# Vector program cut into segments behind the gathered rows, indices made one head ahead, one accumulator per head

**Trace summary.** How to read it: one execution, slowest core, us unless ns; L and a number is a source line. 1 busy time by engine, 2 the same in 40 slices (tenths; PEclk the granted TensorE clock), 3 DMA queues, 4 the chain that set the end, 5 groups by cost and what they waited for, 6 DMA issues and landing times.

```text
span 2727.5 us, 38932 instructions
## 1 busy us (share of the span) xinstructions
PE 1938.7 (71%) x9094; PEld 1441.5 (53%) x9094; DVE 2130.5 (78%) x8152; ACT 1375.4 (50%) x3060; POOL 2021.7 (74%) x2056
## 2 busy tenths in 40 slices
PE   7677778777878888888645566656656677666676
PEld 5455556555656666666533444444444455454554
DVE  5888878878888888888777777777777777787774
ACT  5566566656566666666543333343333443444433
POOL 2777777777777777777777777777777777777774
PEclk8577777767777878888667777777878787788878
DMA  3333433333333343433333333333333333333332
GB/s 91 107 118 117 120 117 103 116 118 119 116 111 111 117 120 115 118 104 103 102 104 105 103 105 103 104 105 102 104 103 105 104 104 106 104 103 104 106 105 65
DMA packets 105737, 292.39 MB, mean 107 GB/s; under 512 B 33488, under 2 KB 37200, under 8 KB 103376
## 3 DMA queue, kind: packets, MB, share of 16 engines
q0 software_dynamic: 98304, 268.57, 34.0%
q1 hardware_dynamic: 6960, 21.59, 2.4%
q10 hardware_dynamic: 288, 0.28, 0.0%
HBM read 289.25 MB, written 1.05 MB: 106 GB/s over the span
## 4 chain that ended last, share of the span: by engine, by line
POOL 48%; issue 24%; PE 11%; DVE 6%; DMA 6%; ACT 4%; POOLq 1%; DVEq 0%; ACTq 0%; PEldq 0%
POOL rows L358 48%; DMA rows<-kv,idx 5%; PE p_c L837 3%; PE p_o L874 2%; PE p_x L799 1%; DVE acc_odd L1160 1%; PE p_s L863 1%; PE p_c L767 1%; DVE acc L1160 1%; PE p_s L830 1%; ACT pt L442 1%; PE p_s L831 0%; DVE max_half L1258 0%; DVE v L1115 0%; ACT k_t L448 0%
## 5 line engine op out<-in xcount | busy, mean ns | idle before, releaser
L358 POOL DMA_INDIRECT rows<-kv,idx x2048 | 2001.4, 977 | 652.7 <-issue 614.0
L874 PE MATMUL p_o<-pt,v 128*128 128x128 f32 x2560 | 504.2, 366 | 214.5 <-ACT pt L442 214.3
L1160 DVE SCALAR_TENSOR_TENSOR acc<-rows,wgt,acc 128x256 f32<-128x256 f32 x896 | 430.2, 480 | 222.5 <-DMA rows<-kv,idx 175.5
L1160 DVE SCALAR_TENSOR_TENSOR acc_odd<-rows,wgt,acc_odd 128x256 f32<-128x256 f32 x896 | 429.1, 479 | 216.0 <-DMA rows<-kv,idx 214.3
L874 PEld LDWEIGHTS p_o<-pt,v 128*128 128x128 f32 x2560 | 453.4, 269 | 265.6 <-ACT pt L442 265.6
L799 PE MATMUL p_x<-cst,prob 128*128 128x128 f32 x1280 | 268.6, 367 | 214.9 <-ACT prob L487 204.5
L863 PE MATMUL p_s<-k_t,q_t 128*128 128x512 f32 x640 | 389.4, 748 | 29.0 <-PE p_o L874 18.1
L442 ACT ACTIVATE pt<-p_x 128x512 f32<-128x512 f32 x560 | 317.9, 594 | 118.4 <-PE p_x L799 114.3
L799 PEld LDWEIGHTS p_x<-cst,prob 128*128 128x128 f32 x1280 | 213.1, 193 | 234.1 <-issue 132.5
L837 PEld LDWEIGHTS p_c<-k_t,pt 128*128 128x128 f32 x1920 | 306.8, 242 | 28.5 <-ACT pt L442 19.7
L837 PE MATMUL p_c<-k_t,pt 128*128 128x32 f32 x1920 | 301.0, 313 | 8.3 <-ACT pt L442 8.0
(11 more groups left out here) (180 smaller groups left out, 2774.4 us busy)
## 6 DMA issues: line engine op xcount, KB each, us to landing
rows<-kv,idx POOLq DMA_INDIRECT x2048, 2.8
v<-adj SPq DMA_DIRECT2D x16, 1024.0 KB, 5.0
out<-x SPq DMA_DIRECT2D x16, 64.0 KB
x<-x SPq DMA_DIRECT2D x2, 384.0 KB, 4.7
rows<-wqpk SPq DMA_DIRECT2D x1, 512.0 KB, 9.8
rows<-keys SPq DMA_DIRECT2D x1, 512.0 KB, 11.6
wq_s<-wq SPq DMA_DIRECT2D x1, 512.0 KB, 11.5
wo_s<-wo SPq DMA_DIRECT2D x1, 512.0 KB, 12.8
```

The lines of the kernel that those rows point to most:

```text
L358: nc.gpsimd.indirect_dma_start(out=rows[:, k, :], out_offset=None, in_=kv, in_offset=bass.IndirectOffsetOnAxis(ap=idx[:, h, k:k + 1], axis=0),
L874: blocks(prob, 4 * chunks, lambda m, block_t: nc.tensor.matmul(p_o[:, 0:P], v[:, m, h % MH, :], block_t, start=(m == 0), stop=(m == 4 * ch ...
L1160: ins = nc.vector.scalar_tensor_tensor(to, rows[:, k, :], wgt[:, h, k:k + 1], to, ALU.mult, ALU.add)
```

**Starting point.**

| what | before |
|---|---|
| median time, 3 runs | 2721.82 us |
| the profiled execution's own time | 2729.51 us |
| its span | 2727.5 us |
| TensorE busy | 1938.7 us (71%) |
| VectorE (DVE) busy | 2130.5 us (78%) |
| ScalarE (ACT) busy | 1375.4 us (50%) |
| GpSimd (POOL) busy | 2021.7 us (74%) |
| mean granted TensorE clock | 0.772 |
| DMA, mean over the span | 107 GB/s |

**Reference program.**

```python
x = x + gnn(layernorm(x), adj, W, a, gamma, beta)        # 4 heads, softmax over 2048 neighbours
# second layer, per head h and token n:
q = layernorm(x) @ Wq * DIM ** -0.5
sim = einsum('pbnhd,pkhd->pbnhk', q_pk, pk_keys)         # 2 halves x 128 keys
scores, idx = top_k(sim, 16)                             # of each half
score = scores[0][..., :, None] + scores[1][..., None, :]
index = idx[0][..., :, None] + idx[1][..., None, :] * 128
final, pk_idx = top_k(score.reshape(..., 256), 16)
w, ind = softmax(final), take_along_axis(index, pk_idx) + h * 128 ** 2
k = einsum('bnhk,bnhkd->bnhd', w, keys_table[ind])       # 16 rows of 128 values
v = einsum('bnhk,bnhkd->bnhd', w, values_table[ind])
x = x + causal_attention(q, k, v) @ Wo
```

**Change tried.** The search and the index computation are cut into small functions. In head h the search is still that of head h+2, but the index computation (match, pick, sum, end) is now that of head h+1 and lies between rows 5 and 8; before, it was that of head h+2 and lay behind row 10. `acc_odd` goes: ScalarE starts one sum from row 0, and VectorE adds rows 1 to 15 to it one behind the other. The ScalarE program of a head puts the copies for head h+2 and the start of the sum last; before, the copies sat inside the attention's copies.

```diff
-        acc_odd = sb("acc_odd", [P, 2, 2 * D])
@@ ScalarE
-            def start_sums(t, h):
+            def start_sum(t, h):
...
-                for k, to in ((0, acc[:, h % 2, :]), (1, acc_odd[:, h % 2, :])):
-                    act.wait_ge(row_in[k], nth(t, h) * 16)
-                    nc.scalar.activation(to, rows[:, k, :], ACT.Copy, scale=wgt[:, w, k:k + 1]).then_inc(started, 1)
+                act.wait_ge(row_in[0], nth(t, h) * 16)
+                nc.scalar.activation(acc[:, h % 2, :], rows[:, 0, :], ACT.Copy, scale=wgt[:, w, 0:1]).then_inc(started, 1)
...
-            weights(0, 1)
-            start_sums(0, 0)
+            start_sum(0, 0)
...
                     if first or h > 1:
-                        attend_copies(t, h - 2, chunks_of(first, h - 2), None if norm_now else between)
+                        attend_copies(t, h - 2, chunks_of(first, h - 2))
+                    if h < pieces:
+                        graph_exp(t, h)
+                    if h + 1 < pieces or pieces == MH:
+                        graph_relu(t, h + 1, (0, 1))
                     if norm_now:
                         sqrt_step()
-                    if h < pieces:
-                        graph_exp(t, h)
-                    if choose:
-                        weights(t, h + 2)
-                    if h + 1 < pieces or pieces == MH:
-                        graph_relu(t, h + 1, (0, 1))
+                    if h < MH - 1 or nxt:
+                        weights(t, h + 1)
...
                         take_sim(t, (h + 3) // 2)
+                    if choose:
+                        choice_copies(t, h + 2)
                     if h < MH - 1 or nxt:
-                        start_sums(t, h + 1)
+                        start_sum(t, h + 1)
@@ VectorE
             def combine(t, h, rows_now):
 
+                to = acc[:, h % 2, :]
                 for k in rows_now:
-                    to = acc_odd[:, h % 2, :] if k % 2 else acc[:, h % 2, :]
                     dve.wait_ge(row_in[k], nth(t, h) * 16)
-                    if k == 2:
-                        dve.wait_ge(started, nth(t, h, 2, 1))
-                    elif k > 3:
-                        dve.wait_ge(*done[k % 2])
+                    if k == 1:
+                        dve.wait_ge(started, nth(t, h))
+                    else:
+                        dve.wait_ge(*done[0])
...
             def combine_end(t, h):
-                even = acc[:, h % 2, :]
-                dve.wait_ge(*done[1])
-                nc.vector.tensor_tensor(even, even, acc_odd[:, h % 2, :], ALU.add).then_inc(acc_ready, 1)
+                dve.wait_ge(*done[0])
+                dve.sem_inc(acc_ready, 1)
...
             choose_a(0, 1)
-            choose_b(0, 1)
...
+                    combine(t, h, (1,))
                     if first or h > 2:
                         add_head(t, h - 3, chunks_of(first, h - 3))
...
-                    combine(t, h, range(2, 4))
+                    combine(t, h, (2,))
...
-                    if h < 6 or nxt:
-                        choose_a(t, h + 2, fill=True)
-                    else:
-                        combine(t, h, range(4, 8))
+                    if choose:
+                        choose_first(t, h + 2)
+                    combine(t, h, (3,))
+                    if choose:
+                        choose_place(h + 2, 0)
+                    combine(t, h, (4,))
+                    if choose:
+                        choose_place(h + 2, 1)
+                    combine(t, h, (5,))
+                    if follow:
+                        index_match(t, h + 1)
+                    combine(t, h, (6,))
+                    if follow:
+                        index_pick(t, h + 1)
+                    combine(t, h, (7,))
+                    if follow:
+                        index_sum(t, h + 1)
+                    combine(t, h, (8,))
+                    if follow:
+                        index_end(t, h + 1)
+                    if choose:
+                        choose_second(h + 2, 0)
+                        choose_second(h + 2, 1)
+                    combine(t, h, (9,))
                     if h < pieces:
-                        graph_piece(t, h, (2, 3))
...
+                        graph_piece(t, h, (2,))
+                    combine(t, h, (10,))
+                    if h < pieces:
+                        graph_piece(t, h, (3,))
...
+                    combine(t, h, (11,))
+                    if choose:
+                        choose_place_second(h + 2, 0)
+                        choose_place_second(h + 2, 1)
+                    if masks:
+                        mask_quarter(g, int(h < GH), 0)
+                    combine(t, h, (12,))
+                    if choose:
+                        choose_pairs(h + 2)
...
+                    combine(t, h, (13,))
+                    if choose:
+                        choose_top(h + 2)
...
+                    combine(t, h, (14,))
+                    if choose:
+                        choose_low(t, h + 2)
...
-                    elif h < 6 or nxt:
-                        choose_b(t, h + 2, fill=True)
-                    else:
-                        combine(t, h, range(11, 15))
                     combine(t, h, (15,))
                     combine_end(t, h)
```

More of the change, by code:

```diff
@@ L488, in attend_exp, with attend_copies @@
                                          accum_out=psum_row[:, b, i:i + 1]).then_inc(aexp_ready, 1 if chunks > 1 else 2)
-            def attend_copies(t, h, chunks, between=None):
+            def attend_copies(t, h, chunks):
                 for g in range(chunks):
                     take_x()
-                    if g == min(2, chunks) - 1 and between:
-                        between()
                 act.wait_ge(ot_ready, nth(t, h))
@@ L1147, in front_b @@
                 norm_apply(xn2[:], x1[:, t, :]).then_inc(xn2_ready, 1)
-            done = [None, None]
+            done = [None]
             def combine(t, h, rows_now):
+                to = acc[:, h % 2, :]
                 for k in rows_now:
-                    to = acc_odd[:, h % 2, :] if k % 2 else acc[:, h % 2, :]
                     dve.wait_ge(row_in[k], nth(t, h) * 16)
-                    if k == 2:
-                        dve.wait_ge(started, nth(t, h, 2, 1))
-                    elif k > 3:
-                        dve.wait_ge(*done[k % 2])
+                    if k == 1:
+                        dve.wait_ge(started, nth(t, h))
+                    else:
+                        dve.wait_ge(*done[0])
                     ins = nc.vector.scalar_tensor_tensor(to, rows[:, k, :], wgt[:, h, k:k + 1], to, ALU.mult, ALU.add)
@@ L1162, in combine, with halves_of, choose_first @@
                         ins.then_inc(row_free, 1)
-                        done[1] = (row_free, nth(t, h, RING_PARTS, k // 4) + RING_PARTS)
+                        done[0] = (row_free, nth(t, h, RING_PARTS, k // 4) + RING_PARTS)
                     else:
-                        done[k % 2] = (dve_step, mark(ins))
+                        done[0] = (dve_step, mark(ins))
             def combine_end(t, h):
-                even = acc[:, h % 2, :]
-                dve.wait_ge(*done[1])
-                nc.vector.tensor_tensor(even, even, acc_odd[:, h % 2, :], ALU.add).then_inc(acc_ready, 1)
[L1172 to L1179, removed]
+                dve.wait_ge(*done[0])
+                dve.sem_inc(acc_ready, 1)
+            value, index = best[:, 0], best[:, 1]
+            found = [[None, None] for _ in range(3)]
+            paired = [None]
+            def halves_of(h):
+                return [sim[:, (h // 2) % 2, h % 2, half, :] for half in range(2)]
+            def choose_first(t, h):
                 if h % 2 == 0:
@@ L1183, in choose_a @@
                 dve.nop(nofuse=True)
-                s = [sim[:, (h // 2) % 2, h % 2, half, :] for half in range(2)]
-                value, index = best[:, 0], best[:, 1]
-                m = [mark(nc.vector.max(value[:, f, 0:8], s[f])) for f in range(2)]
+                s = halves_of(h)
                 for f in range(2):
-                    dve.wait_ge(dve_step, m[f])
-                    mark(nc.vector.max_index(besti[:, f, 0:8], value[:, f, 0:8], s[f]))
-                m = [mark(nc.vector.match_replace(rest[:, f, :], value[:, f, 0:8], s[f], LOWEST)) for f in range(2)]
@@ L1191, in choose_a, with choose_place @@
[L1191 to L1197, removed]
+                    found[0][f] = mark(nc.vector.max(value[:, f, 0:8], s[f]))
+            def choose_place(h, f):
+                s = halves_of(h)
+                dve.wait_ge(dve_step, found[0][f])
+                mark(nc.vector.max_index(besti[:, f, 0:8], value[:, f, 0:8], s[f]))
+                found[1][f] = mark(nc.vector.match_replace(rest[:, f, :], value[:, f, 0:8], s[f], LOWEST))
@@ L1198, in choose_a, with choose_second, choose_place_second, choose_pairs @@
+            def choose_second(h, f):
```

(100 more changed lines are left out.)

5 lines of the change are left out of this document (removed).

**Estimate beforehand.** GpSimd was taken to bound the kernel: 2048 gathers times 1.25 us is 2560 us, plus 73 us before, 29 us behind and about 60 us of longer gathers; minus 12 us, the forecast was 2710 us, range 2695 to 2725.

**After the run.** The edit cost 0.71% of the run time.

The changed kernel takes 2740.72 us (median of 4 runs, 2736.63 to 2744.62), the kernel before 2721.73 us (4 runs, 2721.03 to 2723.03). The ratio is 1.0071, with a 95% interval of 1.0053 to 1.0088: 19.0 us slower.

A forecast was written before the change was run, and what follows sets the result against it.

The forecast's parts named there:

- GpSimd bounds the kernel: Whole kernel: GpSimd issues 2048 gathers, usually 0.95 us plus 0.30 us of issue, hardly ever waiting for indices or ring places.
- about 60 us: Rest of the span, put down to gathers over 0.95 us: about 40 us in the first half, 15 us in the second.
- Gathers that begin during a row sum are the long ones: Several long gathers begin while VectorE is in a row sum; sums starting as rows land leave gathers at 0.95 us.
- small segments bring fewer of them: Small segments behind each row let VectorE start more sums at the landing, most in the first half.
- The forecast gain of 12 us: A quarter of the 55 us of long gathers was expected to go, mostly in the first half: minus 12 us.
- The slack of the indices: Indices behind row 8: sums start at 8.4 us, rows and segments 8.5, copies up to 1.7; ready 18.6 of 20.3 us.
- The strongest way to the other side: Late sums in heads 0, 1, 5, 6 of eight tiles: about 1 us wait each, no shorter gathers, 2740 us; slower 0.15.
- The addition of two sums goes: At the kernel's end, the only place VectorE's order pays directly, the addition of two sums (0.42 us) goes.

**Why the prediction was wrong.**

The forecast was 2710 us (2695 to 2725), faster; the measured time is 2740.72 us, slower by 19.0 us. The cause has two parts, which overlap a little. GpSimd, which never waited for indices before, now waits for them in the first half, because ScalarE starts the sums behind more work and the indices are only one head ahead. And gathers get long where VectorE runs a row sum, an index product (one of two elementwise steps that pick the indices) and a row sum back to back. With ScalarE's start of the sum put ahead of the copies alone, the changed kernel took 2727.59 us; with pieces of the search put behind the index products alone, 2729.86 us; with both, 2720.51 us, where the kernel before took 2723.6 to 2723.7 us beside them. So the first edit takes off 15.1 of the 19.0 us, the second 12.8, and both 22.1. That shows these two orders, ScalarE's and VectorE's, to be the main cause.

1. GpSimd bounds the kernel. Right: it issues 2048 gathers nearly without a pause, 2001.4 us of gathers and 624.0 us of idle before, 2000.5 and 632.2 us after. Span follows their sum. The rest of "about 60 us" is a loose sum: it is 65.5 us, of which 55.8 are what the gathers take over 0.95 us each, and some 10 us come from a pause that is 0.305 us in the mean and not 0.30.

2. Gathers that begin during a row sum are the long ones, and small segments bring fewer of them. The first half of this step is right: in the trace of before, 306 gathers that began in a row sum took 1.065 us in the mean, 60 that began in an index product 1.201 us, and the other 1682 took 0.953 us (worked out from the timeline; the last 0.08 us of a sum or a product are left out). The Trainium skill, page "SBUF — State Buffer", section "Who interferes with whom", says that a VectorE instruction with two inputs in SBUF contends with a GpSimd instruction that reads SBUF; the trace agrees, with 1.065 and 1.201 us against 0.953. The forecast gain of 12 us, most of it in the first half, failed. In the second half gathers took 4.7 us less, and only 80 began in a row sum, 114 before. In the first half they took 3.7 us more: there VectorE is behind, rows have long landed, and each segment runs into the next row sum with no gap. The number that began in a row sum rose there from 192 to 212, and their mean from 1.067 to 1.140 us, since a sum, an index product and a sum held many of them: of 28 gathers of 1.5 to 1.73 us, against one before, 24 are in the first half. So the step was wrong on the number of collisions where VectorE is behind, and left out how long a collision of three instructions lasts.

3. The slack of the indices: those of the next head, made behind row 8, were to be ready 18.6 us after a head's first gather, with the next head's first gather due at 20.3 us, "that holds, barely". This step failed, and it is what turned the sign. It took as its late case a head whose first row sum on VectorE begins 8.4 us after the first gather. But the trace of before holds one that begins 13.4 us after it (head 1 of tile 2; ScalarE's own start is 12.4 us after it), which cost nothing there, since the indices for the next head had been ready 16.6 us before they were used. The step's own terms give 23.6 us for that head, over 20.3. In the changed kernel its first row sum came 16.3 us after the first gather, as ScalarE had the copies right in front of the start; with their table load of 1.28 us they took 2.7 us, where the prediction had at most 1.7. The indices were ready 23.8 us after the first gather, and GpSimd waited 4.33 us. With the sum started ahead of the copies that wait fell to 0.90 us; with the square root put back to its old place alone it was still 2.89 us. Over the second half, where nothing is late, the first gather of a head comes 5.9 to 6.5 us after its indices in the mean; before it was 20.2 to 20.8 us. The change spent 14 us of slack in every head, and the heads that were late already had nothing left. That it takes both, the late start and the spent slack, one run shows: with one accumulator alone, and the indices still two heads ahead, a sum started 16.6 us after the head's first gather, later than any in the changed kernel, and GpSimd waited nowhere.

4. The strongest way to the other side, 2740 us by waits of about 1 us in four heads of eight tiles with no shorter gathers, met the time by luck. Its mechanism was right in kind: GpSimd waits for indices because ScalarE starts sums late. But 32 such waits add 22 to 32 us to 2721.8, depending on whether the usual 0.30 us is in them, so its terms give 2744 to 2754 us and not 2740. And the traced execution has three waits, two of them of 4.3 us at head 2 of tiles 2 and 3, some 8 us in all, and part of the time is the long gathers, which it left out.

5. The addition of two sums goes (0.42 us at the end). It can't be seen beside the rest. With one accumulator alone in the order before, the kernel took 2727.00 us, 3.3 us more than before (ratio 1.0013, 1.0002 to 1.0025), with no wait for indices and no gather over 1.5 us. Why, no row tells.

Three things stay open. With the index computation moved ahead of everything else in the head, the kernel took 2741.30 us and the sums started later still (11.8 us after the first gather in head 1 instead of 9.7); with the graph layer's last two pieces moved forward, ScalarE's wait for their maximum went (36.5 to 3.7 us) and the starts stayed (10.2 us), so that wait is not what makes them late. The two traces differ by 6.4 us where the medians differ by 19.0; how the waits and the long gathers share the other executions was not seen. And within one kernel the executions with a lower granted TensorE clock are mostly the longer ones: of ten of the kernel with search pieces behind the products, the shortest (2723.51 us) had a mean of 0.772 and the longest (2738.16 us) 0.761. The median clock was 0.766 in the changed kernel, and 0.775 in 25 runs of the kernel before, so part of the 19.0 us may go with it. It doesn't put the kernels in their order: with both edits the kernel took 2720.51 us at 0.770, with the graph pieces moved 2732.61 us at 0.764.

**What to carry to other kernels.**

Slack that no wait shows is still in use: before work is moved nearer to its deadline, look for the latest case in the trace, not for a typical one, and do the sum with that. Where one engine sets the pace, what slows its instructions counts as much as what it waits for; count how long a chain of colliding instructions is, not only how many there are, and put instructions of another kind between them. An order that is good for an engine that keeps up can be bad where it is behind, so cost it separately for both stretches.

**What the runs showed of the hardware.**

An indirect DMA of GpSimd kept it busy for 0.95 us when VectorE was in neither a row sum nor an index product at its start, and up to 1.73 us when sum, product and sum followed each other without a gap. With a piece of the search put behind each product, and all else the same, gathers over 1.5 us fell from 28 to 4 and 2048 gathers took 1983.5 us instead of 2000.5 us. A long gather is not a longer transfer: GpSimd itself is busy for longer, and the next gather is issued as much later (one that began at 419.75 us took 1.71 us, and the next began 0.30 us behind it). The rows landed 1.8 us after a gather's end, in the median, both for 11 gathers over 1.5 us and for 93 usual ones whose landing the trace of the changed kernel tells.

ScalarE loaded a table in 1.28 us, twice in the 15.7 us between a head's first gather and the start of its sum.
